# Six more identity products on TensorE ahead of the degree products of graph 2

**Profile.** The page is one execution under the profiler, slowest core; times in us unless marked ns, Lnnn a source line. Parts: engine busy times, 40 slices in busy tenths (PEclk is TensorE's granted clock), DMA queues, the critical chain, the costliest instruction groups (busy, mean ns, idle before and its releaser), DMA issues.

```text
span 75.7 us, 1800 instructions; the slowest of 8 cores (73.1 to 75.7 us)
## 1 busy us (share of the span) xinstructions
PE 64.9 (86%) x467; PEld 60.9 (80%) x467; DVE 53.1 (70%) x188; ACT 43.5 (57%) x103; POOL 15.6 (21%) x43
## 2 busy tenths in 40 slices
PE   0997599999199997799999999999999999999200
PEld 0996589999199995599998989888999999889100
DVE  1065827789999387999891999969943529815980
ACT  0612236465985698893779679997525270457310
POOL 3016063338986920005200000000000000000000
PEclk9999999999995699999999999999999999999995
DMA  0898999980000289000000000000000001200004
GB/s 0 165 72 292 295 305 308 234 234 19 0 4 4 16 119 167 18 4 0 0 0 0 0 0 0 9 0 0 0 0 0 9 0 53 90 4 0 0 0 139
DMA packets 2890, 4.85 MB, mean 64 GB/s; under 512 B 320, under 2 KB 1728, under 8 KB 2880
## 3 DMA queue, kind: packets, MB, share of 16 engines
q1 hardware_dynamic: 1872, 3.03, 14.3%
q0 software_dynamic: 576, 1.18, 8.5%
q10 hardware_dynamic: 432, 0.53, 3.0%
HBM read 4.21 MB, written 0.52 MB: 62 GB/s over the span
## 4 chain that ended last, share of the span: by engine, by line
PE 63%; DVE 9%; DMA 8%; issue 8%; ACT 5%; DVEq 1%; ACTq 1%; SPq 1%
PE bank L458 8%; PE bank L460 8%; PE bank L459 8%; DMA adjT_sb<-adjT 8%; PE bank L465 5%; PE bank L605 3%; PE bank L606 3%; PE bank L614 3%; PE bank L494 3%; PE bank L507 2%; PE bank L563 2%; PE bank L669 2%; PE bank L526 2%; PE bank L644 2%; PE bank L687 2%
## 5 line engine op out<-in xcount | busy, mean ns | idle before, releaser
L465 PE MATMUL bank<-ident 128*128 128x128 f32 x72 | 12.5, 324 | 2.0 <-POOL ident L363 2.0
L465 PEld LDWEIGHTS bank<-ident 128*128 128x128 f32 x72 | 11.2, 235 | 1.9 <-issue 1.9
L458 PE MATMUL bank<-diffH,w2H 128*128 128x256 f32 x34 | 10.0, 294 | 0.0
L459 PE MATMUL bank<-diffH,w2L 128*128 128x256 f32 x34 | 9.6, 283 | 0.0
L460 PE MATMUL bank<-diffL,w2H 128*128 128x256 f32 x34 | 9.6, 283 | 0.0
L417 POOL TENSOR_TENSOR rstd<-var,minus_half 128x2 f32<-128x2 f32 (+1 forms) x6 | 5.4, 901 | 14.3 <-DVE var L1158 14.3
L458 PEld LDWEIGHTS bank<-diffH,w2H 128*128 128x128 f32 x34 | 6.4, 189 | 0.2
L459 PEld LDWEIGHTS bank<-diffH,w2L 128*128 128x128 f32 x34 | 6.4, 189 | 0.0
L460 PEld LDWEIGHTS bank<-diffL,w2H 128*128 128x128 f32 x34 | 6.4, 189 | 0.0
L605 PE MATMUL bank<-oddH,w2H 128*128 128x256 f32 x18 | 4.8, 292 | 0.4 <-ACT oddH L866 0.4
L494 PE MATMUL bank<-maskT 128*128 128x2 f32 x16 | 2.5, 259 | 2.7 <-DVE maskT L1136 2.7
(11 more groups left out here) (172 smaller groups left out, 200.9 us busy)
## 6 DMA issues: line engine op xcount, KB each, us to landing
adjT_sb<-adjT SPq DMA_DIRECT2D x3, 256.0 KB, 10.1
w_raw<-conv SPq DMA_DIRECT2D x1, 576.0 KB, 10.9
w_raw<-conv SPq DMA_DIRECT2D x1, 512.0 KB, 9.5
out<-c SPq DMA_DIRECT2D x4, 128.0 KB, 1.7
ihH<-ih POOLq DMA_DIRECT2D x1, 384.0 KB, 4.9
ihL<-ih POOLq DMA_DIRECT2D x1, 384.0 KB, 6.0
adjT_sb<-adjT ACTq DMA_DIRECT2D x1, 256.0 KB, 6.5
x_sb<-tokens SPq DMA_DIRECT2D x1, 256.0 KB, 9.8
```

Of the source, the lines that this page charges most:

```text
L458: pe.matmul(result, wH, mH, start=start, stop=False, skip_group_check=shared)
L459: pe.matmul(result, wL, mH, start=False, stop=False, skip_group_check=shared)
L465: pe.matmul(P_hT[0][:, 0:128], ident[:, :], ident[:, :], start=True, stop=True)
```

**Starting point.**

| what | value |
|---|---|
| time, median of 3 runs (lowest, highest) | 77.21 us (76.93, 78.81) |
| span of the profiled execution, slowest core (core 6) | 75.7 us |
| spans of cores 0 to 7 in it | 75.2, 75.2, 73.6, 75.6, 73.7, 75.2, 75.7, 73.1 us |
| mean granted clock of cores 0 to 7 | 0.960, 0.976, 0.999, 0.957, 0.983, 0.962, 0.964, 1.000 |
| TensorE matmul busy, share of the span | 64.9 us, 86% |
| VectorE, ScalarE, GpSimd busy | 70%, 57%, 21% |
| chain that ended last | TensorE 63%, VectorE 9%, DMA 8%, issue 8%, ScalarE 5% |

**Reference program.**

```python
h = jnp.maximum(_layernorm(x, axis=-1), 0.0)          # x: (32, 256, 128)
x = x + _L0_gnn_ref(h, adj, W, a)                     # attention over the rows of adj, then elu
h = jnp.maximum(_layernorm(x, axis=-1), 0.0)
x = x + _L1_gnn_ref(h, adj, ...)
# L0: h = input @ W; e = leaky_relu(h @ (a1 + a2)); logits = where(adj > 0, e, NEG)
#     elu(softmax(logits) @ h)
# L1: x_conv = relu(bn(conv17(relu(bn(conv1(x))))) + x)
#     A = exp(-dist(x @ w_se.T)) * mask;  x_nmp = A @ relu(x @ w_msg.T)
#     a GRU cell with input [x_conv, x_nmp] and state x
```

**Modification.** Six calls of `spare(1)`, each one identity product of 128 by 128, are added behind the last tap sum and ahead of the degree products of graph 2. Nothing else changes.

```diff
             spare(1)
             tap_sum(7)
+            spare(1)
+            spare(1)
+            spare(1)
+            spare(1)
+            spare(1)
+            spare(1)
             spare(1)
             degrees(2)
             spare(1)
```

**Outcome.** Faster: a run takes 1.4% less time than it did.

The kernel after takes 76.04 us (median of 4 runs, 76.02 to 76.20); the kernel before took 77.75 us in the 4 runs it is compared with (76.93 to 78.81). The ratio is 0.9855, with a 95% interval from 0.9815 to 0.9895. The ratio leaves out executions of the kernel before that were marked as disturbed, which is why it is nearer to 1 than 76.04 / 77.75. By this ratio the change gains 1.5%, about 1.1 us of 77.2; between the medians of all executions lie 1.7 us.

The account below looks back on a forecast made before the run. The prediction took graph 2's mask from VectorE, not TensorE, to bound the kernel here. It summed 77.2 us + 0 direct cost - 1.0 to 1.3 us for the clock dip to 76.1 us, range 75.4 to 77.2 us.

Parts of the forecast that it names:

- What bounds the kernel at this place: Ahead of graph 2's degree products, TensorE waits 1.54 us on the slowest core until VectorE delivers the mask at 20.6 us.
- What six products take: Six identity products placed in TensorE's gap were to take about 0.67 us, about 0.11 us each.
- The direct cost on the path: Six products, shorter than the shortest gap of 1.32 us, leave the degree products' start unchanged: cost nil.
- The remaining gap: TensorE's idle time ahead of graph 2's degree products was to shrink to 0.65 to 1.1 us.
- The clock stays up: The dip to 0.50 soon after the gap, seen on five of eight cores, was to go on most or all.
- The worth of a fall: From graph 2's degree products to the end, a dip costs 1.0 us, up to 1.3 us on cores dipping early.
- The counter-case: The remaining 0.65 to 1.1 us of idleness still lets one core's clock fall, so time stays 77.2 us; no separate chance given.

**Why the prediction was right.**

The main cause is shown: the six identity products shorten TensorE's idle gap ahead of the degree products of graph 2, where it waits for VectorE's mask, from 1.32 to 1.78 us to 0.31 to 0.57 us, and the granted clock no longer falls to half speed behind it. In the trace before, five of eight cores fell for about 3.5 us; after, none. From the start of the degree products of graph 2 to the start of the last matmul, core 6 of the kernel before needed 70.27 - 20.63 = 49.6 us with a fall, and core 2, without one, 68.16 - 19.52 = 48.6 us. The five cores with a fall needed 49.6 to 49.9 us and the three without one 48.6 us; the eight cores of the kernel after need 48.6 to 48.9 us. A fall costs 1.0 to 1.3 us there, about the measured gain of 1.1 us. One of 20 later executions of the unchanged kernel before says the same: no core had a mean granted clock under 0.978 or a span over 74.6 us in it, and it took 76.12 us, about as much as the kernel after.

- *What bounds the kernel at this place: the mask, not TensorE.* Right. TensorE still waits for VectorE's mask after the change, 0.31 us on the slowest core.
- *What six products take: 0.67 us.* Wrong by a factor of two. The prediction took the "x8" and "x10" of the timeline for products; they are instructions, and an identity product is two of them. With fourteen instructions where there had been two, the products last 1.73 us instead of 0.39 us: 1.34 us for six, 0.22 us each.
- *The direct cost on the path is nil, since six products take less than the shortest gap.* Right in outcome, and by luck: 1.34 us is not less than the shortest gap before, 1.32 us. It held because on every core of the trace after products and remaining gap together came to 1.65 us or more (1.34 + 0.31). With twelve products, which take 2.7 us, there is no gap left and the time was 76.84 us instead of 76.04 us.
- *The remaining gap: 0.65 to 1.1 us.* Wrong by the same term; it is 0.31 to 0.57 us. The error helped the case, as a smaller gap made it surer that no core falls, but the case didn't hang on it: two products left 1.26 to 1.39 us, and no core fell in that trace.
- *The clock stays up on most cores and, in most executions, on all.* Right. No core fell in the trace after. In its four executions the lowest mean granted clock of any core was 0.978, where cores with a fall before had 0.957 to 0.976, and the cores with the lowest clocks (up to 0.981) had spans of 73.3 to 74.3 us, where those with a fall had 75.2 us or more.
- *The worth of a fall: 1.0 to 1.3 us, and so 76.1 us.* Right in size: 1.0 to 1.3 us by the traces, and the kernel took 76.04 us. That the time was met within 0.1 us is partly luck. The sum started from 77.2 us, the median of three executions of the kernel before, and with a fourth the median became 77.75 us.
- *The counter-case, that one core still falls and sets the time.* It did not come with six products. It probably shows with two products in place of six: 76.34 us, with one execution at 76.83 us in which a single core had a clock of 0.958.

That it is the gap, and not the products as such, follows from two runs. With the six products moved to the far side of the degree products, the gap stayed at about 1.8 us, four of eight cores fell, and the kernel took 78.63 us; 1.3 us of this is the products themselves, which there lie on the path, and the falls come on top. With the six products in place but the mask put off by 1.3 us, the gap was 1.38 to 1.86 us, six of eight cores fell, and the kernel took 79.94 us; with the same delay and twelve products the gap was at most 0.52 us, it took 77.55 us and no core fell.

What stays open: why one core falls after a gap of 1.5 us and another keeps its clock after 1.8 us. Open, too, is how much the change gains in the usual execution. In 15 of the 20 later executions of the kernel before (77.77 to 79.08 us), the slowest core had a clock of 0.937 to 0.953 and a span of 76.2 us or more, more than one short fall explains. With the gap stretched to about 3.1 us, falls of twice the length came with clocks of 0.938 to 0.944, so those executions may have had such a double fall; no trace was taken of one. None of the twelve executions with two, six or twelve products ahead of the degree products and no delay took more than 77.05 us, so the gain over such executions would be about 2 us and not 1.1 us, but this comparison is between separate sets of runs.

**What to carry to other kernels.**

On a kernel whose time is that of the slowest of eight cores, compare the cores before comparing engines: a row of granted clocks in which some cores have 1.00 and others 0.96, with spans 2 us apart, points to a gap that sometimes lets the clock fall. Fill a wait of TensorE with unneeded products up to just below the shortest gap of any core, and read their price from a run of them in the timeline, counting instructions and not calls: here 0.22 us a call, nothing while they fit, and 0.8 us for the kernel when twelve stood where six had fitted. Put them into the wait and not behind it: behind it, four of eight cores still fell, the same six cost 1.3 us themselves, and the kernel took 78.63 us instead of 76.04 us.

**What the runs showed of the hardware.**

- An idle gap of 1.5 to 1.9 us is enough for the granted clock to fall from 2.4 to 1.2 GHz, but not on every core: in the traces of three kernels with such gaps on most cores, 5, 4 and 6 of eight cores fell, 15 of the 21 cores whose gap was 1.51 to 1.86 us. The shortest gap with a fall was 1.51 us, and one of 1.83 us brought none. Gaps of 1.26 to 1.39 us brought none on 11 cores, gaps of 0.57 us or less none on 24, and gaps of 2.80 to 3.26 us one on all eight. The Trainium skill, "TensorE: Matmul & The Clock Gate", section "Why this matters for your kernels", advises that no idle gap between bursts of matmuls be longer than about 3 us. The traces here differ: half of that was enough to lose the clock, and the measurement decides.
- After a gap of 1.5 to 1.9 us the clock falls not in the gap but 0.5 to 2.3 us after work has begun again (worked out from the mean clocks of the windows around the 15 falls). On core 6 before, work began at 20.63 us, and the clock was still full from 21 to 22 us and fell within the next one. A fall is thus to be put down to the gap ahead of it, as the runs with the gap closed and opened again show, and not to the instructions it strikes. After gaps of 2.80 us and more it came inside the gap on five of eight cores.
- A fall after a gap of 1.5 to 1.9 us lasts about 3.5 us, and one after 2.8 us or more about 7 us on six of eight cores and about 3.5 us on the other two.
